# The second feed-forward product tile by tile over both halves of W2, with W2 in other buffers and the bias rows added by DMA

### What does this kernel compute?

```python
h = jnp.maximum(_layernorm(x), 0.0)
# layer 0: masked attention, then
attn_out = attn_out @ Wo + bo
h1 = _layer_norm(h + attn_out, g1, be1)
ff = jax.nn.relu(h1 @ W1 + b1) @ W2 + b2        # W1 512x1024, W2 1024x512
x = x + _layer_norm(h1 + ff, g2, be2)
h = jnp.maximum(_layernorm(x), 0.0)
# layer 1
alpha, beta = h @ wc, h @ wn
gamma = segment_sum(beta[dst], src) / counts[:, None]
x = x + alpha + gamma + bias
# layer 2: four experts of two graph layers each, two of them chosen per node; layer 3: one graph layer
```

### Which lines change?

Each row tile now goes over both halves of W2 before the next tile starts, and the transposes of finished tiles stand among the later tiles. A third pair of weight buffers lies over the space of the attention's third exponential buffer; `home` says which pair a unit uses and `w_free` what it waits for. ScalarE splits `W2A` ahead of `W1B`, and GpSimd `W2A` after `W1B` as before. The degree row's product and the small product for `reach` move behind `beta_rows(2)`, the first of them to another bank with its copy on ScalarE. VectorE runs the chain of one tile to its end before the next. The four added rows are no longer loaded: GpSimd issues DMAs that add them in place, three of 512 rows and, for `bias`, four of one tile each.

```diff
+    w_hi.append(place("w_hi2", [P, 4, D], F32R, rVZ + 2 * MAT))
+    w_lo.append(place("w_lo2", [P, 4, D], F32R, rVZ + 3 * MAT))
...
-    rows_in = [("L0_gnn_bv", 0), ("L0_gnn_bo", 1), ("L0_gnn_g1", 2), ("L0_gnn_be1", 3),
-               ("L0_gnn_b2", 0), ("L0_gnn_g2", 1), ("L0_gnn_be2", 2), ("L1_gnn_bias", 3),
-               ("L3_gnn_b", 0)]
-    BV, BO, GAMMA1, BETA1, B2, GAMMA2, BETA2, BIAS1, B3 = range(len(rows_in))
+    rows_in = [("L0_gnn_bv", 0), ("L0_gnn_g1", 2), ("L0_gnn_be1", 3), ("L0_gnn_g2", 1), ("L3_gnn_b", 0)]
+    BV, GAMMA1, BETA1, GAMMA2, B3 = range(len(rows_in))
...
-    ln_order += [(LN2, 0)] + [x for t in range(1, NT) for x in ((LN2, t), (LN3, t - 1))] + [(LN3, NT - 1)]
+    ln_order += [(k, t) for t in range(NT) for k in (LN2, LN3)]
...
+        def w_free(u, first):
+
+            if u < 2:
+                return first
+            if u == W2A:
+                return pv_done, 2 * (STEPS - 2)
+            return w_spent[u - 3] if u <= FIRST_EXPERT + 1 else w_spent[u - 2]
+
+        def hi_no(u):
+            return {W1B: 3, W2A: 2}.get(u, u + 1)
+
+        def home(u):
+            return {W2A: 2, W2B: 0, WN: 1, WC: 2}.get(u, u % 2)
+
...
-            ahead = {W1B: [B2, GAMMA2], W2A: [BETA2, BIAS1], FIRST_EXPERT + 1: [B3]}
+            ahead = {W1B: [GAMMA2], FIRST_EXPERT + 1: [B3]}
...
             def split_lo(u):
-                gp.wait_ge(hi_made, u + 1)
-                gp.wait_ge(*(w_spent[u - 2] if u >= 2 else (wo_done, NT)))
-                s = u % 2
-                gp.tensor_tensor(w_lo[s][:, 0:2], stage[s][:, 0:2], f32(w_hi[s][:, 0:2]), ALU.subtract)
-                gp.tensor_tensor(w_lo[s][:, 2:4], stage[s][:, 2:4], f32(w_hi[s][:, 2:4]), ALU.subtract)\
+                gp.wait_ge(hi_made, hi_no(u))
+                gp.wait_ge(*w_free(u, (wo_done, NT)))
+                s, h = u % 2, home(u)
+                gp.tensor_tensor(w_lo[h][:, 0:2], stage[s][:, 0:2], f32(w_hi[h][:, 0:2]), ALU.subtract)
+                gp.tensor_tensor(w_lo[h][:, 2:4], stage[s][:, 2:4], f32(w_hi[h][:, 2:4]), ALU.subtract)\
                   .then_inc(lo_made, 1)
 
             def split_lo_tile(u, k):
 
                 if k == 0:
-                    gp.wait_ge(hi_made, u + 1)
-                s = u % 2
-                ins = gp.tensor_tensor(w_lo[s][:, k], stage[s][:, k], f32(w_hi[s][:, k]), ALU.subtract)
+                    gp.wait_ge(hi_made, hi_no(u))
+                s, h = u % 2, home(u)
+                ins = gp.tensor_tensor(w_lo[h][:, k], stage[s][:, k], f32(w_hi[h][:, k]), ALU.subtract)
                 if k == DT - 1:
                     ins.then_inc(lo_made, 1)
+
+            def add_bias1(t):
+                gp.wait_ge(ln_out, ln_out_no(LN3, t))
+                gp.dma_start(x_sb[:, t, :], d["L1_gnn_bias"].unsqueeze(0).to_broadcast([P, D]), accum_op=ALU.add)\
+                  .then_inc(bias1_added[t], 16)
 
...
+            def add_row(name, target, done):
+                gp.dma_start(target[:], d[name].unsqueeze(0).unsqueeze(0).to_broadcast([P, NT, D]),
+                             accum_op=ALU.add).then_inc(done, 16)
...
-            gp.wait_ge(digits_made, 1)
-            add_row(BO, 0, h_sb, bo_added)
             gp.wait_ge(total_ask, 1)
             for k in range(DT - 1):
                 split_lo_tile(W1A, k)
             gp.wait_ge(sums_made, 1)
             split_lo_tile(W1A, DT - 1)
+            gp.wait_ge(ln_out, ln_out_no(LN0, NT - 1))
+            add_row("L0_gnn_be2", x_sb, be2_added)
+            gp.wait_ge(tr_done, tr_no(T0, NT - 1))
+            add_row("L0_gnn_bo", h_sb, bo_added)
             for i in range(DIRECT, STEPS):
 
                 e = e_bufs[i % E_BUFS]
                 gp.wait_ge(exp_done, 2 * i + 1)
                 gp.wait_ge(sums_made, i)
                 gp.tensor_tensor(pool_sum[:], e[:, 0:2], e[:, 2:4], ALU.add).then_inc(pool_half, 1)
-            gp.wait_ge(sums_made, STEPS)
-            add_row(BO, 1, h_sb, bo_added)
-            gp.wait_ge(prob_done, 2 * STEPS)
-            add_row(BO, 2, h_sb, bo_added)
-            add_row(BO, 3, h_sb, bo_added)
             rstd_of(LN1)
             gp.wait_ge(h_ready, NT)
+            gp.wait_ge(tr_done, tr_no(T1, NT - 1))
+            add_row("L0_gnn_b2", h_sb, b2_added)
             split_lo(W1B)
             gp.memset(ones[:], 1.0).then_inc(ones_made, 1)
             gp.wait_ge(pow_ask, 1)
             gp.tensor_tensor(isd[:], deg_1[:], half_neg.to_broadcast([P, NT]), ALU.pow).then_inc(pow_made, 1)
-            gp.wait_ge(tr_done, tr_no(T1, NT - 1))
-            add_row(B2, 0, h_sb, b2_added)
             split_lo(W2A)
-            for t in range(1, NT):
-                add_row(B2, t, h_sb, b2_added)
             split_lo(W2B)
-            for t in range(NT):
-                add_row(BETA2, t, x_sb, be2_added)
-            split_lo(WN)
+            gp.wait_ge(*w_free(WN, None))
+            for k in range(DT):
+                split_lo_tile(WN, k)
             for k, t in ln_order[2 * NT:4 * NT]:
                 power(ln_no(k, t))
+                if k == LN3 and t >= 1:
+                    add_bias1(t - 1)
+            gp.wait_ge(ln_out, ln_out_no(LN3, NT - 1))
             split_lo(WC)
-            for t in range(NT):
-                gp.wait_ge(ln_out, ln_out_no(LN3, t))
-                add_row(BIAS1, t, x_sb, bias1_added)
+            add_bias1(NT - 1)
...
                     coarse_scores(i + 2, 0)
+            split_hi(W2A)
             attended_out(1)
...
             for j in range(FT):
-                if j == DT:
-                    split_hi(W2A)
+                if j == FT - 1:
+                    split_hi(W2B)
                 act.wait_ge(ff_done, j + 1)
                 nc.scalar.activation(ff_hi[:, j, :], ps[:, j, :], ACT.Relu, bias=b1[:, j:j + 1])\
                   .then_inc(ff_hi_made, 1)
-            split_hi(W2B)
             split_hi(WN)
+            normalise(LN3, 0, h_sb, x_sb, ACT.Relu)
+            transposed_hi(T3, 4, 0)
+            normalise(LN3, 1, h_sb, x_sb, ACT.Relu)
+            transposed_hi(T3, 4, 1)
+            split_hi(WC)
+            normalise(LN3, 2, h_sb, x_sb, ACT.Relu)
+            transposed_hi(T3, 4, 2)
+            normalise(LN3, 3, h_sb, x_sb, ACT.Relu)
+            transposed_hi(T3, 4, 3)
             act.wait_ge(reach_done, 1)
-            nc.scalar.activation(reach_2[:], ps[:, 7, 0:2 * NT].rearrange("p (t w) -> p t w", t=NT), ACT.Copy)\
+            nc.scalar.activation(reach_2[:], ps[:, 4, 0:2 * NT].rearrange("p (t w) -> p t w", t=NT), ACT.Copy)\
               .then_inc(reach_out, 1)
-            for t in range(NT):
-                normalise(LN3, t, h_sb, x_sb, ACT.Relu)
-                transposed_hi(T3, 4, t)
-                if t == NT - 2:
-                    split_hi(WC)
+            act.wait_ge(deg_done, 1)
+            nc.scalar.activation(inv_in_row[:], ps[:, 5, :], ACT.Copy).then_inc(deg_made, 1)
...
-            v.wait_ge(deg_done, 1)
-            nc.vector.tensor_copy(inv_in_row[:], ps[:, 4, :]).then_inc(deg_made, 1)
-
-
             g2_row = wait_row(GAMMA2)
 
             def x1_finish(t):
-                v.wait_ge(be2_added, t + 1)
+                v.wait_ge(be2_added, 16)
                 link(norm_scaled(LN2, t, g2_row, x_sb[:, t, :], x_sb[:, t, :]))
                 norm_stats(LN3, t, x_sb)
 
-            for t in range(NT):
+            def y_in(t):
                 v.wait_ge(w2_done, t + 1)
-                v.wait_ge(b2_added, t + 1)
+                v.wait_ge(b2_added, 16)
                 ins = nc.vector.tensor_tensor(h_sb[:, t, :], ps[:, t, :], h_sb[:, t, :], ALU.add)
                 ins.then_inc(y2_read, 1)
-                if t >= 2:
-                    norm_shift(LN3, t - 2)
                 v.wait_ge(y2_read, t + 1)
                 norm_stats(LN2, t, h_sb)
-                if 1 <= t < NT - 1:
-                    x1_finish(t - 1)
-            transposed_lo(T3, 4, 0)
-            x1_finish(NT - 2)
-            transposed_lo(T3, 4, 1)
-            norm_shift(LN3, NT - 2)
-            x1_finish(NT - 1)
-            transposed_lo(T3, 4, 2)
-            norm_shift(LN3, NT - 1)
-            transposed_lo(T3, 4, 3)
+
+            for t in range(NT):
+                y_in(t)
+                x1_finish(t)
+                norm_shift(LN3, t)
+                if t >= 1:
+                    transposed_lo(T3, 4, t - 1)
+            transposed_lo(T3, 4, NT - 1)
...
-            for half in range(2):
+            def w2_rows(t, half):
                 hi, lo = weights(W2A + half)
                 pe.wait_ge(ff_lo_made, DT * (half + 1))
-                for t in range(NT):
-                    for k in range(DT):
-                        f = half * DT + k
-                        last = mm3(ps[:, t, :], ff_hi[:, f, col(t)], ff_lo[:, f, col(t)], hi[:, k, :],
-                                   lo[:, k, :], f == 0, f == FT - 1)
-                    last.then_inc(w2_done if half else w2_half_done, 1)
-                if half == 0:
```

(75 more changed lines are left out.)

### What did one profiled run look like?

The page is one execution under the profiler, slowest core; times in us unless marked ns, Lnnn a source line. Parts: engine busy times, 40 slices in busy tenths (PEclk is TensorE's granted clock), DMA queues, the critical chain, the costliest instruction groups (busy, mean ns, idle before and its releaser), DMA issues.

```text
span 473.3 us, 5934 instructions
## 1 busy us (share of the span) xinstructions
PE 450.0 (95%) x2096; PEld 327.8 (69%) x2096; DVE 315.1 (67%) x570; ACT 190.5 (40%) x265; POOL 165.7 (35%) x110
## 2 busy tenths in 40 slices
PE   7999999979899998799999999999999999999996
PEld 3456544434359886678778788888888888888765
DVE  5999868999997986958865935342262237133864
ACT  5898734555133421252632353044303342227230
POOL 4000221212233996266242444144444444344100
PEclk9999999999999999799999999999999999999999
DMA  8760000000031244004011222222220332020002
GB/s 276 190 258 1 1 2 0 24 0 0 1 111 46 89 152 156 6 16 182 3 26 64 90 89 90 89 89 112 89 90 13 117 149 77 24 89 1 0 1 89
DMA packets 22474, 34.34 MB, mean 73 GB/s; under 512 B 5680, under 2 KB 5936, under 8 KB 22448
## 3 DMA queue, kind: packets, MB, share of 16 engines
q1 hardware_dynamic: 22160, 33.85, 20.3%
q10 hardware_dynamic: 288, 0.13, 0.1%
HBM read 32.93 MB, written 1.05 MB: 72 GB/s over the span
## 4 chain that ended last, share of the span: by engine, by line
PE 70%; DVE 18%; issue 6%; ACT 2%; POOL 1%; DVEq 1%; DMA 1%; POOLq 0%
PE ps L1236 15%; PE ps L1238 15%; PE ps L1237 15%; PE ps L1298 4%; PE ps L1309 4%; PE ps L1265 3%; PE ps L1264 3%; DVE rsum L947 2%; PE ps L1386 2%; DVE stats L754 2%; PE ps L1291 2%; DVE e_sb L384 2%; DVE one_src L828 1%; PE ps L1249 1%; PE ps L1565 1%
## 5 line engine op out<-in xcount | busy, mean ns | idle before, releaser
L463 POOL TENSOR_TENSOR w_lo<-w_stage,w_hi 128x1024 fp32r<-128x1024 f32 x22 | 53.6, 2434 | 129.7 <-ACT w_hi L554 118.9
L554 ACT ACTIVATE w_hi<-w_stage 128x2048 fp32r<-128x2048 f32 x23 | 43.9, 1909 | 61.8 <-PE ps L1238 61.8
L464 POOL TENSOR_TENSOR w_lo<-w_stage,w_hi 128x1024 fp32r<-128x1024 f32 x22 | 57.3, 2604 | 0.0
L1236 PE MATMUL ps<-w_hi,hid_hi 128*128 128x512 f32 x128 | 49.9, 390 | 0.5 <-DVE hid_lo L1147 0.5
L1237 PE MATMUL ps<-w_lo,hid_hi 128*128 128x512 f32 x128 | 49.8, 389 | 0.0
L1238 PE MATMUL ps<-w_hi,hid_lo 128*128 128x512 f32 x128 | 49.8, 389 | 0.0
L1236 PE MATMUL ps<-T_hi,w_hi 128*128 128x512 f32 (+1 forms) x112 | 41.0, 366 | 0.4 <-POOL w_lo L464 0.4
L1237 PE MATMUL ps<-T_lo,w_hi 128*128 128x512 f32 (+1 forms) x112 | 40.2, 359 | 0.0
L1238 PE MATMUL ps<-T_hi,w_lo 128*128 128x512 f32 (+1 forms) x112 | 40.2, 359 | 0.0
L1145 DVE TENSOR_SCALAR tmp<-ps,bl 128x512 f32<-128x512 f32 x16 | 12.0, 749 | 39.9 <-ACT hid_hi L705 39.9
L828 DVE TENSOR_SCALAR one_src<-iota_n,edge_m,edge_w 128x256 f16 x128 | 34.1, 334 | 0.4 <-POOL edge_w L500 0.4
(11 more groups left out here) (216 smaller groups left out, 998.2 us busy)
## 6 DMA issues: line engine op xcount, KB each, us to landing
w_stage<-in_L_gnn_Wr SPq DMA_DIRECT2D x8, 1024.0 KB, 5.0
w_stage<-in_L_gnn_Wl SPq DMA_DIRECT2D x8, 1024.0 KB, 5.0
w_stage<-in_L_gnn_W SPq DMA_DIRECT2D x5, 1024.0 KB, 6.6
x_sb<-in_x SPq DMA_DIRECT2D x4, 256.0 KB, 3.7
w_q<-in_L_gnn_Wq SPq DMA_DIRECT2D x1, 1024.0 KB, 7.6
w_k<-in_L_gnn_Wk SPq DMA_DIRECT2D x1, 1024.0 KB, 10.0
w_v<-in_L_gnn_Wv SPq DMA_DIRECT2D x1, 1024.0 KB, 5.9
w_o<-in_L_gnn_Wo SPq DMA_DIRECT2D x1, 1024.0 KB, 10.3
```

What stands on the lines that cost most here:

```text
L463: gp.tensor_tensor(w_lo[s][:, 0:2], stage[s][:, 0:2], f32(w_hi[s][:, 0:2]), ALU.subtract)
L464: gp.tensor_tensor(w_lo[s][:, 2:4], stage[s][:, 2:4], f32(w_hi[s][:, 2:4]), ALU.subtract)\
L554: nc.scalar.activation(w_hi[u % 2][:], stage[u % 2][:], ACT.Copy).then_inc(hi_made, 1)
L1236: nc.tensor.matmul(goal, a_hi, b_hi, start=start, stop=False, **kw)
```

### How long did it take before?

| what | value |
|---|---|
| median of 3 runs | 477.36 us |
| the profiled execution, its own time | 475.42 us |
| its span on the core | 473.3 us |
| TensorE busy | 450.0 us, 95% |
| VectorE, ScalarE, GpSimd busy | 315.1, 190.5, 165.7 us |
| chain that ended last | PE 70%, DVE 18%, issue 6%, ACT 2% |

### What was expected?

TensorE was taken to bound the stretch except in a few gaps: 7.5 us removed less 5.8 given back, plus up to 1 us from GpSimd's row adds gone, about 2.4 us gained, giving 475.0 us, 8 in 10 between 471.5 and 478.4.

### Did it help?

Change in run time: -0.33%.

| kernel | median, us | range, us | executions | ratio to before, 95% interval |
|---|---|---|---|---|
| before | 477.36 | 475.73 to 477.85 | 9 | 1 |
| after | 475.63 | 474.11 to 476.62 | 9 | 0.9967 (0.9953 to 0.9982) |

The kernel became 1.7 us faster, 0.3%. In a repetition the same two kernels took 476.24 us before and 475.96 us after, a ratio of 0.9993 (0.9981 to 1.0005); so the gain lies between nothing and 1.7 us. Most of the difference between the two measurements is in the kernel before, 1.1 us, and not in the kernel after, 0.3 us.

The account below looks back on a forecast made before the run.

Parts of the forecast that it names:

- The removable 7.5 us: TensorE's gaps around the second feed-forward product: waits of 2.0 us (degree diagonal) and 3.4 us (normalised rows), lowered clock some 2.1 us.
- The second half of W2: Wanted after one tile's first half; GpSimd's split makes it ready at 172.3 us, so TensorE waits 2.3 us.
- VectorE late for the first tile: VectorE's small degree work comes first and ends at 178 us, while the first tile is done at 175.5 us.
- The lag: VectorE's chain per tile, 5.6 or 6.2 us against TensorE's 5.4; TensorE waits about 1 us (first rows) and 2.5 us (third tile).
- The sum: 7.5 us removed less 5.8 given back, plus up to 1 us from GpSimd's row adds gone: about 2.4 us gained.
- The strongest slower way: DMA issue of 2 to 3 us on GpSimd ahead of W1B's split and the roots, clock falling again: 479.5 us.
- Its other half: Part of the slower way to 479.5 us: the clock falls again in TensorE's waits.

### Why was the prediction right or wrong?

The prediction was 475.0 us (471.5 to 478.4), 2.4 us gained; measured were 475.63 us and 1.7 us, 0.3 us in the repetition. The time and its direction held, but by luck: the order tile by tile, put at 1.7 us gained, lost 2.7 us, and the rows added by DMA, put at up to 1 us, gained 3.0 us or more.

**The main cause.** The gain is that of the rows added by DMA. With them alone the kernel took 473.41 and 473.26 us beside 476.30 and 476.24 us before (ratios 0.9949 and 0.9943). The order tile by tile, for which the prediction counted most of the gain, costs 2.7 us on top of them (475.96 against 473.26 us side by side), and with the rows added by GpSimd it is 6.8 us slower than before (483.04 us). In the old order, GpSimd without its row adds stands idle beside part of VectorE's small degree work. Two of its operations on 128x4 values took 2.2 and 2.3 us while GpSimd ran and 0.17 us each while it was idle, and the four for the diagonal 3.01 and 0.86 us; so the degree diagonal was ready at 175.2 us and not at 180.1, ahead of TensorE, which before waited 2.0 us for it.

The Trainium skill, "SBUF — State Buffer", section "SBUF: two separate sides", states that VectorE and GpSimd share a pair of ports by an exclusive lock, held for a whole instruction, against VectorE's operations in a 2-port mode or with two SBUF inputs. The trace agrees: in the kernel after, VectorE's scaling of 128x4 values begun at 170.07 us ended at 172.17, with GpSimd's step that ended at 172.14.

**The removable 7.5 us: waits right, clock partly wrong.** The prediction took 2.0 us of waiting for the diagonal, 3.4 us for normalised rows and 2.1 us of lowered clock as removed. The two waits went from 5.4 to 0.9 us, and those 0.9 us it had foreseen among the new waits. The lowered clock it took as removed came back: from 202.4 to 205.8 us the granted clock was 0.50. Eight matmuls begun 0.427 us apart and not 0.228 make 1.6 us of that.

**The second half of W2: right.** Its low part was estimated ready at 172.3 us, with a wait of 2.3 us; TensorE's first matmul with it began at 172.20 us after 2.38 us.

**VectorE late for the first tile: right.** The degree work in front was to hold it until 178 us, with the tile done at 175.5; it began at 177.74 us, with the tile done at about 174.9.

**The lag: right in size, short by one wait.** One tile's chain on VectorE was put at 5.6 us and 6.2 us with a low part; it took 5.60 (183.34 less 177.74) and 6.22 us (189.56 less 183.34). The waits that follow from it, for the first rows and for the low part of the third tile, were put at 1 and 2.5 us and were 0.91 and 2.58 us; in a second execution they were nothing and 2.03 us. The wait for the last tile's low part, 0.52 us, was not in the sum.

**The sum.** Given back were 2.38 + 0.91 + 2.58 + 0.52 = 6.4 us of waits and 1.6 us of clock, 8.0 us against 7.5 removed; the stretch in the traces is 0.64 us longer (46.27 against 45.63 us). The prediction gave back 5.8 us.

**The step that failed** is how the gain was shared out: 7.5 less 5.8 us, 1.7 us gained, for the order, "plus up to 1 us from GpSimd's row adds being gone". The adds by DMA are worth 3.0 us in the old order (476.24 to 473.26 us) and 7.1 us in the new one (483.04 to 475.96 us), where GpSimd's adds would stand ahead of the split of the second half of W2 and beside the degree work that VectorE must end before the first tile. The 2.0 us of waiting for the diagonal, counted to the order, go with the DMA adds alone. Against the kernel with those alone the order removes 3.4 us of waits for normalised rows and brings 6.4 us of new ones, and its stretch is 3.4 us longer (46.27 against 42.88 us).

**The strongest slower way** was an issue of 2 to 3 us on GpSimd. It took 1.32 us ahead of the split of the second half of W1, which GpSimd could not have begun earlier anyway, since ScalarE's part was made only at 150.55 us; TensorE's wait there was 0.37 us, before 0.41. Each issue of a `bias` row took 0.86 to 0.92 us. Its other half did come: the clock fell again behind the waits.

**What stays open.** In the traces the kernel after is not ahead of the kernel before, whose four traces have spans of 473.3 to 474.0 us and whose executions reach 476.1 us of span. Where its longer executions spend the rest was seen in one case only, a second fall of the clock in the attention, and the 1.7 us of the first measurement are not accounted for in the stretch of the change. How often the clock falls may be part of it: all nine executions of after in that measurement had a mean granted clock of 0.991 or more, and in the repetition 5 of 12 had 0.989 or less. The clocks of the kernel before in the first measurement are not known.

What the order could have been worth was shown as well: with the low part of the third tile made in the middle of the last chain, the kernel took 471.83 us, since the wait of 2.58 us went, and with it the falls of the clock that came behind it.

### What carries over to other kernels?

- When one engine is idle more in one order and another engine does small work beside it, price the two parts of a change apart: here 3.0 us gained by the relief of GpSimd and 2.7 us lost by the new order looked like one small gain. Price them in both orders too: the same relief was worth 7.1 us once the new order was in.
- In an order that lets one engine's chain follow tile by tile, compare the chain with the other engine's time for a tile. Here 6.2 us of VectorE against 5.4 us of TensorE let the lag grow to 2.6 us, and what the last tile of the first product must give to the next stage should stand ahead of the rest of that tile's chain: moving one operation of 0.7 us was worth 4 us, 2.7 us of them without any help from the clock.

### What did the runs show of the hardware?

**GpSimd's work stretches some of VectorE's small operations by up to 2 us each.** Scalings of 128x4 values took 0.17 us with GpSimd idle; scalings, casts and subtractions of such values took 2.1 to 2.3 us beside its steps of 2.4 us and 1.0 to 1.2 us beside its steps of 1.25 us: the operation ends when GpSimd's step ends. Reciprocals of the same 128x4 values were not stretched: 0.17 and 0.18 us beside GpSimd's steps too, at 169.87 and 173.46 us in the kernel after.

**An accumulating DMA takes long to land, and it is cheap to issue.** The rows added by DMA, after (KB each, us from issue to landing):

```profile
x_sb<-in_L_gnn_be POOLq DMA_DIRECT2D x1, 1024.0 KB, 11.3
h_sb<-in_L_gnn_bo POOLq DMA_DIRECT2D x1, 1024.0 KB, 15.5
h_sb<-in_L_gnn_b POOLq DMA_DIRECT2D x1, 1024.0 KB, 9.7
...
x_sb<-in_L_gnn_bias POOLq DMA_DIRECT2D x4, 256.0 KB, 4.0
```

In the kernel after, each issue of 1 MB took GpSimd 1.3 to 1.8 us, where four adds took it 5.0 us. Each of the seven DMAs had more time than its landing took before its target was read. In the old order with the DMA adds VectorE waited for the four `bias` rows, 8.0 and 7.7 us in all in two traces; TensorE's wait behind that was 0.7 and 0.5 us, before 0.5. The Trainium skill, "DMA: Bandwidth & Descriptors", section "Anatomy of one DMA — SWDGE (gpsimd) path", gives a fit of 2.0 us plus the bytes by 436 GB/s, an estimate of 4.4 us for 1 MB; the accumulating ones here took 9.7 to 15.5 us (the two longest were in flight together), and the measurement decides. Plain loads of 1 MB into the stages, from the queue of SyncE, took 5.0 to 5.9 us.

**The clock's falls come in some executions and not in others.** The same wait of 2.4 us for W2 was followed by a fall to half clock (1.2 of 2.4 GHz) in two traces and not in the first trace of after. The wait for the low part of the third tile was followed by one in both traces of after (2.6 and 2.0 us), and by none in the kernel with the second half of W2 split earlier (2.6 us). None of 47 executions of the kernel before had a mean granted clock above 0.993; two of the 21 of the kernel after had 0.999, and they were its two quickest (474.11 and 474.15 us). Each fall behind such a wait lasted 3.0 to 3.6 us, with TensorE busy; those of the kernel before in its stretch 6.5 to 7 us, with TensorE idle for some 1.5 us behind their start.
